# A complex convolution on half-array tiles, with part of the complex product on GpSimd

### What does this kernel compute?

```python
def tno2d(v, g):                       # N = M = 56
    a = jnp.zeros((NUM_HEADS, 2 * N, 2 * M, HEAD_DIM), dtype=g.dtype)
    a = a.at[:, _RI[:, None], _CI[None, :], :].set(g)
    vf = jnp.fft.rfft2(v, s=(2 * N, 2 * M), axes=(2, 3))
    af = jnp.fft.rfft2(a, axes=(1, 2))
    y = jnp.fft.irfft2(vf * af[None], s=(2 * N, 2 * M), axes=(2, 3))
    return y[:, :, :N, :M, :]
```

### What was edited?

- The matrices of both height transforms are laid out on parts of the PE array. `image_h` uses four 64 x 64 tiles: rows 0 or 64 for four channels each, columns 0 or 64 for the real and the imaginary part. The channels' padding from 56 to 64 is gone from `conv_in`.
- `back_w` writes its real part to partitions 0 to 56 and its imaginary part to 64 to 120, one channel at a time. `back_h` then contracts over both in one matmul for four channels; two such matmuls stand on the two column halves.
- ScalarE copies x_half in one piece, and copies y_sb, which VectorE did before.
- GpSimd adds the two cross products (the imaginary part); `terms` has two buffers. VectorE makes the cross products first.
- TensorE's order is back_w(n), back_h(n-1), image_h(n+3), image_w(n+2).

```diff
...
-    t.V = dram("conv_in", (BATCH, SIDE, EXP, PADW))
+    t.V = dram("conv_in", (BATCH, SIDE, EXP, SIDE))
...
-        v_sb = [sb(f"v_sb{n}", [128, 2, ROWS, PADW]) for n in range(2)]
+        v_sb = [sb(f"v_sb{n}", [128, 2, ROWS, SIDE]) for n in range(2)]
...
+    HC = CC // 2
...
-        v_in = [sb(f"v_in{n}", [HK, CC * PADW]) for n in range(2)]
-        x_half = [sb(f"x_half{n}", [120, CC // 2, 2, NF]) for n in range(2)]
-        terms = sb("terms", [NFFT, 4, PC])
+        v_in = [sb(f"v_in{n}", [64 + SIDE, HC * SIDE]) for n in range(2)]
+        x_half = [sb(f"x_half{n}", [64 + SIDE, 2, HC * NF]) for n in range(2)]
+        terms = [sb(f"terms{n}", [NFFT, 4, PC]) for n in range(2)]
         prod = [sb(f"prod{n}", [NFFT, 2, PC]) for n in range(2)]
-        q_half = sb("q_half", [2 * NF, CC // 2, 2, SIDE])
-        y_sb = [sb(f"y_sb{n}", [2 * SIDE, CC // 2, SIDE]) for n in range(2)]
-        ps_x, ps_q, ps_y = psum("ps_x"), psum("ps_q"), psum("ps_y")
+        q_half = sb("q_half", [64 + NF, CC, SIDE])
+        y_sb = [sb(f"y_sb{n}", [64 + SIDE, HC, SIDE]) for n in range(2)]
+        ps_x, ps_q, ps_y = psum("ps_x", (128, 2, 512)), psum("ps_q"), psum("ps_y")
         ps_z = [[psum(f"ps_z{m}{n}") for n in range(2)] for m in range(2)]
...
             def image_h(n, b):
-                pe.wait_ge(v_loaded[b % 2], (n - b) * 8 + (b // 2 + 1) * 16)
+                pe.wait_ge(v_loaded[b % 2], (n - b) * 16 + (b // 2 + 1) * 32)
                 pe.wait_ge(x_half_r, n + 1)
-                for c in range(CC // 2):
-                    last = pe.matmul(ps_x[0:120, c * 2 * NF:(c + 1) * 2 * NF], v_in[b % 2][:, c * 2 * PADW:c * 2 * PADW + 120], k.fwd_h[:],
-                                     start=True, stop=True)
+                pe.sem_inc(x_seen, 1)
+                for c in range(HC):
+                    for r in range(2):
+                        rows = slice(64 * r, 64 * r + SIDE)
+                        for ri in range(2):
+                            last = pe.matmul(ps_x[64 * ri:64 * ri + SIDE, r, c * NF:(c + 1) * NF], v_in[b % 2][rows, c * SIDE:(c + 1) * SIDE],
+                                             k.fwd_h[rows, ri * NF:(ri + 1) * NF], start=True, stop=True)
                 last.then_inc(x_ps, 1)
             def image_w(n, b):
                 pe.wait_ge(x_half_r, n + 2)
                 pe.wait_ge(terms_r, n + 1)
                 for x in range(2):
-                    last = pe.matmul(ps_z[b % 2][x][0:NFFT, 0:PC], k.fwd_w[:, x, :], x_half[b % 2][:].rearrange("p c a f -> p (c a f)"), start=True, stop=True)
+                    last = pe.matmul(ps_z[b % 2][x][0:NFFT, 0:PC], k.fwd_w[:, x, :], x_half[b % 2][:].rearrange("p r x -> p (r x)"), start=True, stop=True)
                 last.then_inc(z_ps, 1)
             def back_w(n, b):
-                pe.wait_ge(prod_r, n * 2 + 4)
-                for c in range(CC // 2):
+                pe.wait_ge(prod_r, n + 2)
+                pe.wait_ge(prod_i_r, n + 3)
+                pe.wait_ge(q_r, n + 1)
+                for c in range(CC):
                     for x in range(2):
-                        last = pe.matmul(ps_q[0:2 * NF, c * NFFT:(c + 1) * NFFT], prod[b % 2][:, x, c * 2 * NF:(c + 1) * 2 * NF],
-                                         k.inv_w[:, x, :], start=(x == 0), stop=(x == 1))
+                        for ri in range(2):
+                            last = pe.matmul(ps_q[64 * ri:64 * ri + NF, c * SIDE:(c + 1) * SIDE], prod[b % 2][:, x, c * NF:(c + 1) * NF],
+                                             k.inv_w[:, x, ri * SIDE:(ri + 1) * SIDE], start=(x == 0), stop=(x == 1))
                 last.then_inc(q_ps, 1)
             def back_h(n):
-                pe.wait_ge(q_r, n + 1)
+                pe.wait_ge(q_r, n + 2)
                 pe.wait_ge(y_r, n + 1)
-                for x in range(2):
-                    last = pe.matmul(ps_y[0:2 * SIDE, 0:CC // 2 * SIDE], k.inv_h[:, x, :], q_half[:, :, x, :],
-                                     start=(x == 0), stop=(x == 1))
+                for a in range(2):
+                    last = pe.matmul(ps_y[64 * a:64 * a + SIDE, 0:HC * SIDE], k.inv_h[:], q_half[:, a * HC:(a + 1) * HC, :].rearrange("p c w -> p (c w)"),
+                                     start=True, stop=True)
                 last.then_inc(y_ps, 1)
...
+            def body(c):
                 for b in range(BATCH):
                     n = c * BATCH + b
                     back_w(n, b)
+                    if b or not isinstance(c, int) or c:
+                        back_h(n - 1)
+                    if inside(c, b + 3):
+                        image_h(n + 3, (b + 3) % BATCH)
                     if inside(c, b + 2):
                         image_w(n + 2, b + 2)
-                    back_h(n)
-                    if inside(c, b + 3):
-                        image_h(n + 3, b + 3)
             chunks(pe, body)
+            back_h(NCC * BATCH - 1)
...
             def copy_x(n, b):
                 act.wait_ge(x_ps, n + 3)
-                for a, lo in ((0, 0), (1, 64)):
-                    for x, to in ((0, 0), (1, 64)):
-                        src = ps_x[lo:lo + SIDE, 0:PC].rearrange("p (c x f) -> p c x f", x=2, f=NF)[:, :, x]
-                        last = act.activation(x_half[b % 2][to:to + SIDE, :, a], src, ACT.Copy)
-                last.then_inc(x_half_r, 1)
+                act.activation(x_half[b % 2][:], ps_x[0:64 + SIDE, :, 0:HC * NF], ACT.Copy).then_inc(x_half_r, 1)
+            def copy_q(n):
+                act.wait_ge(q_ps, n + 1)
+                act.wait_ge(y_ps, n)
+                act.activation(q_half[:].rearrange("p c w -> p (c w)"), ps_q[0:64 + NF, 0:CC * SIDE], ACT.Copy).then_inc(q_r, 1)
+            def copy_y(c, b):
+                act.wait_ge(y_ps, c * BATCH + b + 1)
+                act.wait_ge(y_stored[b % 2], c * (BATCH * 16) + (b // 2 + 1) * 32)
+                act.activation(y_sb[b % 2][:].rearrange("p c w -> p (c w)"), ps_y[0:64 + SIDE, 0:HC * SIDE], ACT.Copy).then_inc(y_r, 1)
             def store(c, b):
                 act.wait_ge(y_r, c * BATCH + b + 2)
-                dst = t.Y[b, bass.ds(c * CC, CC), :].rearrange("(c a) (h w) -> a h c w", a=2, w=SIDE)
-                for x in range(2):
-                    act.dma_start(dst[x], y_sb[b % 2][x * SIDE:(x + 1) * SIDE]).then_inc(y_stored[b % 2], 16)
...
                     n = c * BATCH + b
-                    act.wait_ge(q_ps, n + 1)
-                    act.activation(q_half[:].rearrange("p c r w -> p (c r w)"), ps_q[0:2 * NF, 0:CC // 2 * NFFT], ACT.Copy).then_inc(q_r, 1)
+                    last = b or not isinstance(c, int) or c
+                    copy_q(n) if last else first_q()
+                    if last:
+                        copy_y(*before(c, b))
                     if inside(c, b + 3):
                         copy_x(n + 3, b + 3)
-                    if b:
-                        store(c, b - 1)
-                store(c, BATCH - 1)
+                    if last:
+                        store(*before(c, b))
...
+        @block.gpsimd
+        def _(pool):
+            def add(n, b):
+                pool.wait_ge(cross_r, n + 1)
+                pool.wait_ge(z_ps, n + 1)
+                pool.tensor_tensor(prod[b % 2][:, 1, :], terms[b % 2][:, 2, :], terms[b % 2][:, 3, :], ALU.add).then_inc(prod_i_r, 1)
+            def body(c):
+                for b in range(BATCH):
+                    add(c * BATCH + b, b)
+            chunks(pool, body)
         @block.vector
         def _(dve):
-            dve.sem_inc(y_r, 1)
+            for ps in (ps_x, ps_q, ps_y):
+                dve.memset(ps[:], 0.0).then_inc(cleared, 1)
             dve.sem_inc(terms_r, 2)
-            dve.sem_inc(prod_r, 2)
+            dve.sem_inc(prod_r, 1)
+            dve.sem_inc(prod_i_r, 2)
             def multiply(n, b, c):
                 dve.wait_ge(z_ps, n + 1)
-                dve.wait_ge(prod_r, n * 2 + 2)
-                for x, s, z in ((0, 0, 0), (1, 1, 1), (2, 0, 1), (3, 1, 0)):
-                    last = dve.tensor_tensor(terms[:, x, :], k.spec[0:NFFT, s, bass.ds(c * CC, CC), :].rearrange("p c f -> p (c f)"),
+                dve.wait_ge(prod_i_r, n + 1)
+                for x, s, z in ((2, 0, 1), (3, 1, 0), (0, 0, 0), (1, 1, 1)):
+                    last = dve.tensor_tensor(terms[b % 2][:, x, :], k.spec[0:NFFT, s, bass.ds(c * CC, CC), :].rearrange("p c f -> p (c f)"),
                                              ps_z[b % 2][z][0:NFFT, 0:PC], ALU.mult)
+                    if x == 3:
+                        last.then_inc(cross_r, 1)
                 last.then_inc(terms_r, 1)
                 dve.wait_ge(terms_r, n + 3)
-                dve.tensor_tensor(prod[b % 2][:, 0, :], terms[:, 0, :], terms[:, 1, :], ALU.subtract).then_inc(prod_r, 1)
-                dve.tensor_tensor(prod[b % 2][:, 1, :], terms[:, 2, :], terms[:, 3, :], ALU.add).then_inc(prod_r, 1)
-            def copy_y(c, b):
```

(104 more changed lines are left out.)

### What does the profiler show before the change?

How to read it: one execution, slowest core, us unless ns; L and a number is a source line. 1 busy time by engine, 2 the same in 40 slices (tenths; PEclk the granted TensorE clock), 3 DMA queues, 4 the chain that set the end, 5 groups by cost and what they waited for, 6 DMA issues and landing times. The chain is left out here.

```text
span 3452.1 us, 106112 instructions
## 1 busy us (share of the span) xinstructions
PE 3105.7 (90%) x44337; PEld 2447.4 (71%) x44337; DVE 2082.8 (60%) x3843; ACT 1465.4 (42%) x3353; POOL 276.3 (8%) x169
## 2 busy tenths in 40 slices
PE   5686989999999999999999897788988988989887
PEld 4463379777777777777778443577877777777777
DVE  4452532677777777777777575555555555555553
ACT  3464442434343434343343343454544444444441
POOL 0000020000000000000000023111111111111111
PEclk7787889999999999999999998899999999999999
DMA  6876000011111111111111795655655565555552
GB/s 141 244 229 198 1 1 1 21 43 45 42 45 42 44 44 42 44 43 45 42 45 43 305 392 236 107 82 89 109 85 104 88 105 106 92 102 93 100 84 53
DMA packets 997859, 326.10 MB, mean 94 GB/s; under 512 B 859612, under 2 KB 969867, under 8 KB 992395
## 3 DMA queue, kind: packets, MB, share of 16 engines
q1 hardware_dynamic: 674706, 173.46, 24.3%
q10 hardware_dynamic: 322809, 147.46, 15.4%
HBM read 161.40 MB, written 159.42 MB: 93 GB/s over the span
## 5 line engine op out<-in xcount | busy, mean ns | idle before, releaser
L783 ACT ACTIVATE x_half<-ps_x 56x228 f32<-56x228 f32 x1024 | 366.4, 358 | 705.2 <-PE ps_x L729 696.3
L819 DVE TENSOR_TENSOR terms<-spec,ps_z 112x456 f32<-112x456 f32 x1024 | 572.5, 620 | 17.1 <-PE ps_z L737 12.6
L737 PE MATMUL ps_z<-x_half,fwd_w 120*112 120x456 f32 x1024 | 457.9, 570 | 1.0
L744 PE MATMUL ps_q<-inv_w,prod 112*114 112x112 f32 x4096 | 451.1, 263 | 1.5 <-DVE prod L824 1.5
L744 PEld LDWEIGHTS ps_q<-inv_w,prod 112*114 112x114 f32 x4096 | 430.1, 180 | 2.6 <-DVE prod L824 2.6
L1159 PE MATMUL ps_l<-q_mixed,k_blocks 32*64 32x64 f32 x12544 | 232.1, 221 | 74.5 <-issue 72.6
L830 DVE COPY y_sb<-ps_y 112x224 f32<-112x224 f32 x256 | 100.2, 392 | 298.4 <-PE ps_y L752 298.4
L1110 POOL TENSOR_TENSOR k_blocks<-k_mixed,same_of 128x896 f32<-128x896 f32 x112 | 193.3, 1726 | 1068.9 <-ACT k_mixed L1253 1068.9
L1159 PEld LDWEIGHTS ps_l<-q_mixed,k_blocks 32*64 32x64 f32 x12544 | 207.1, 134 | 91.3 <-issue 81.7
L729 PEld LDWEIGHTS ps_x<-fwd_h,v_in 96*120 96x120 f32 x2048 | 257.5, 186 | 13.0 <-DMA v_in<-conv_in 5.4
L729 PE MATMUL ps_x<-fwd_h,v_in 96*120 96x114 f32 x2048 | 257.7, 269 | 6.7 <-DMA v_in<-conv_in 5.0
(11 more groups left out here) (139 smaller groups left out, 4450.5 us busy)
## 6 DMA issues: line engine op xcount, KB each, us to landing
conv_in<-v_sb ACTq DMA_DIRECT2D x112, 256.0 KB, 3.3
v_in<-conv_in SPq DMA_DIRECT2D x256, 112.0 KB
qk_heads<-st_qk ACTq DMA_DIRECT2D x56, 476.0 KB, 4.6
qk_rows<-qk_heads SPq DMA_DIRECT2D x56, 476.0 KB, 6.7
conv_out<-y_sb ACTq DMA_DIRECT2D x512, 49.0 KB
y<-conv_out SPq DMA_DIRECT2D x8, 1792.0 KB, 13.2
x_in<-in_x SPq DMA_DIRECT2D x8, 1568.0 KB, 9.6
shortcut<-short ACTq DMA_DIRECT2D x8, 1568.0 KB, 6.2
```

The source lines that it names most:

```text
L737: last = pe.matmul(ps_z[b % 2][x][0:NFFT, 0:PC], k.fwd_w[:, x, :], x_half[b % 2][:].rearrange("p c a f -> p (c a f)"), start=True, stop=True)
L744: last = pe.matmul(ps_q[0:2 * NF, c * NFFT:(c + 1) * NFFT], prod[b % 2][:, x, c * 2 * NF:(c + 1) * 2 * NF], k.inv_w[:, x, :], start=(x == ...
L783: last = act.activation(x_half[b % 2][to:to + SIDE, :, a], src, ACT.Copy)
L819: last = dve.tensor_tensor(terms[:, x, :], k.spec[0:NFFT, s, bass.ds(c * CC, CC), :].rearrange("p c f -> p (c f)"), ps_z[b % 2][z][0:NFFT, ...
```

### How fast was the old version?

| | |
|---|---|
| median of 3 runs | 3455.01 us (3449.85 to 3470.73) |
| the profiled execution's own time | 3453.9 us |
| its span in the profile | 3452.1 us |
| busy: TensorE, weight loads, VectorE, ScalarE, GpSimd | 90%, 71%, 60%, 42%, 8% |
| VectorE in the convolution: product (L819), difference (L823), copy (L830), ns of one | 620, 633, 392 |
| ScalarE: copy of a piece of x_half (L783), of q_half (L799), ns of one | 358, 544 |
| granted TensorE clock in the windows 1000 to 1300, 1300 to 1600 and 1600 to 1900 us | 1.00 |

### Did it help?

Run time went down by 3.6%.

The changed kernel takes 3331.03 us (median of 4 runs, 3327.41 to 3338.59); the kernel before, run beside it, 3452.43 us. The ratio is 0.9641, with a 95% interval of 0.9607 to 0.9675: 121 us or 3.6% faster. The profiled execution's span is 3325.7 us.

What follows compares the result with a forecast made beforehand. The prediction took TensorE as the convolution's bound, 4.94 us an image. Its terms 1.6, 1.9, 0.55 and 0.45 us gave 4.5 to 4.55 us, 0.4 us less, 100 us over 256 images: 3355 us (3295 to 3440).

Steps and rivals of the forecast that it cites:

- four terms: TensorE's time per convolution image: forward width transform 1.6 us, inverse width 1.9, forward height 0.55, inverse height 0.45.
- VectorE, ScalarE and GpSimd are hidden: In the convolution, VectorE's 4.1 us, ScalarE's 2 us and GpSimd's 0.9 us sum stay behind TensorE; moving work shortens nothing.
- The height transforms shrink: TensorE, per convolution image: forward height transform 0.55 us against 0.84, inverse height transform 0.45 us against 0.76.
- The inverse width transform (`back_w`) grows by 0.2 us: TensorE, per convolution image: 64 records instead of 16 over two tiles, 30 ns each, 1.9 us against 1.72.
- The forward width transform (`image_w`) stays at 1.6 us: TensorE, per convolution image: the forward width transform keeps its 1.6 us.
- The way to the other side: Forward height tiles overlap only two at once, 34.6 ns a record: image 5.35 us, kernel about 3560 us; slower, chance 0.10.

### Why was the prediction right?

The prediction was 3355 us (3295 to 3440), 100 us less; measured were 3331.03 us, 121 us less. Its four terms add up to 4.50 us an image, which is 0.44 us less than before and would be 113 us; it went on with 0.4 us. So 13 of the 21 us by which the total is short went in rounding, and not in a term.

**The main cause.** In the convolution TensorE was never idle: an image took 4.94 us and takes 4.48 us now, 118 of the 121 us over 256 images. The gain is in the two height transforms, `image_h` with 0.27 us and `back_h` with 0.28 us less an image; the forward width transform `image_w` gives 0.09 us of it back. It comes from matmuls that run beside each other on parts of the array where a part of the array idled before, or held zeros. Taken back one at a time in the changed kernel: with the old backward transforms the image takes 4.64 us (3380.71 us), with the old forward height transform 4.76 us (3411.05 us). So in the changed kernel, with its order and its loop, the forward tiles are worth 0.28 us an image and the backward ones 0.16 us, together 0.44 of the 0.46 us. What the new order does for the old, whole-array groups was not run by itself. That it is the running side by side that pays is shown for the inverse width transform `back_w`, whose two column halves lay the data out for the new `back_h`: with the same 32 matmuls ordered column half after column half the image takes 5.99 us and the kernel 3713.48 us. For the height transforms it follows from their prices: at 0.86 ns a column, 57 columns take 49 ns to stream, and `image_h` pays 18 ns a record; the four records of `back_h`, 224 columns each, would stream 0.77 us one after another, and the group takes 0.48 us. The Trainium skill says in "TensorEngine Tiling (Array Packing)", section Key Properties, that tiles work independently, so that their weight loads and matmuls can run in parallel; the trace agrees, with 27 ns a record in pairs against some 50 ns alone.

**VectorE, ScalarE and GpSimd are hidden, so moving work among them shortens nothing.** Right. With the sum and the copy of y_sb back on VectorE, the kernel takes 3332.06 us and the image 4.48 us. ScalarE's merged copy of x_half and the second buffer of `terms` were not taken back alone; TensorE waited for neither engine in the steady images before or after. GpSimd's sum was put at 0.9 us, by scaling a product of twice the columns; it took 1.16 us. It stayed off the path.

**The height transforms shrink.** Right in size: `image_h` from 0.84 to 0.57 us (predicted 0.55), `back_h` from 0.76 to 0.48 us (predicted 0.45). The rate was read from the attention stage, whose small matmuls already stood on tiles: 34.6 ns a record on two column halves, 18.5 ns on four row tiles. `image_h`, on 64 x 64 tiles, pays 0.57/32 = 18 ns.

**The inverse width transform (`back_w`) grows by 0.2 us.** This term was mis-sized: predicted 1.9 us against 1.72, measured 1.72 in both. I had charged 11 ns of overhead for each of its 64 records on top of the streamed columns, so (48 + 11)/2 = 30 ns; it cost 27 ns. The run with the column halves one after the other shows the same: a record alone cost 50 ns, where 48 + 11 make 59. The 11 ns had been fitted to the whole-array groups, and a record on a tile paid little of it.

**The forward width transform (`image_w`) stays at 1.6 us.** A small miss: 1.71 us up to the start of the next group. The weight loads show what happens there. In the whole-array kernel the next group's weights start loading 0.38 us ahead of its first matmul; after the change the first weight load of `back_w` starts together with its first matmul, after an idle time of 0.68 us. This is the timeline of the changed kernel, and after it that of the run with the old, whole-array `back_w`:

```profile
1302.30 0.27 PEld L728 LDWEIGHTS ps_z<-x_half,fwd_w 120*112 120x112 f32 x2
1302.30 1.78 PE L728 MATMUL ps_z<-x_half,fwd_w 120*112 120x456 f32 x4
...
1303.15 0.18 PEld L728 LDWEIGHTS ps_z<-x_half,fwd_w 120*112 120x112 f32 x1 [0.20 <-issue]
1304.01 1.76 PEld L738 LDWEIGHTS ps_q<-inv_w,prod 112*57 112x57 f32 x64 [0.68 <-issue]
1304.01 1.89 PE L738 MATMUL ps_q<-inv_w,prod 112*57 112x56 f32 x64
```

```profile
1302.84 0.18 PEld L737 LDWEIGHTS ps_q<-inv_w,prod 112*114 112x114 f32 x1 [0.21 <-issue]
1303.22 1.76 PE L737 MATMUL ps_q<-inv_w,prod 112*114 112x112 f32 x16
```

With the old forward height transform back in the changed kernel, `image_w` takes 1.62 us although the weights of `back_w` come as late (0.68 us idle). There its own weights load 0.10 us ahead of its first matmul (from 1303.48 and 1303.58 us), while in the changed kernel both start at 1302.30 us. So `image_w` pays some 0.09 us for each of its two ends at which weights are not loaded ahead; this is read from four arrangements, not from a run made for it.

The two misses, -0.18 and about +0.1 us, partly cancelled.

**What the prediction did not see: in the old order and the old loop, the backward tiles lose time.** It has no term for the new order of TensorE's groups, nor for the loop, whose pass holds 8 images where the one before held 16. The backward tiles put alone into the old kernel, with its order (`back_w`, `image_w`, `back_h`, `image_h`: tiles and whole array in turn) and its loop over 16 images, made it slower, 3522.81 us against 3459.47 us beside it. With the loop cut to 8 images per pass they took 3494.12 us; with the new order too (and the other engines' share moved) 3411.05 us, faster than before. So the same matmuls, with `image_h` over the whole array, cost 5.08 us an image when groups on tiles and groups over the whole array alternate, and 4.76 us when the ones on tiles stand together. The Trainium skill has a rule for this in "TensorEngine Tiling (Array Packing)", section Key Properties: changing the tiling mode, and not just the tile, drains TensorE. The trace agrees in kind: the weights of the first matmul behind such a border are not loaded ahead. The 0.32 us is lost where groups meet: `back_w` lasts 1.89 us in either order, but the next group starts 1.82 us after its start in the one and 1.72 us in the other. Up to the next start, `image_w`, `image_h` and `back_h` take 0.10, 0.09 and 0.04 us more in the alternating order. A single price for each stretch of tile groups between whole-array groups did not fit the four arrangements that were run, so what a change of tiles costs by itself stays open. That the order matters as much when `image_h` is on tiles too, as in the changed kernel, was not run.

**The loop.** The backward tiles alone, with 16 images per pass, also left TensorE standing for 1.2 to 1.7 us once a pass. The instruction queue moved 144 packets from 700 to 1700 us there, and none with 8 images per pass, where the gaps were gone.

**The way to the other side** was that the four tiles of `image_h` overlap no further than two and short matmuls cost 34.6 ns a record, so 5.35 us an image. It didn't come: 18 and 27 ns.

### What carries over to other kernels?

Where TensorE is the bound and its matmuls use half of the array, look for a stage of the same kernel that already runs on tiles and take the price of a record from it: interleave the tiles matmul by matmul, and count records as well as columns. Put the groups on tiles next to each other in the engine's order, because alternating them with whole-array groups cost more here (0.32 us an image) than the smaller part of the change brought (0.16 us). Relief of engines that TensorE hides brings nothing. A loop body that holds many more instructions after the change should be looked at for gaps that only "issue" explains, and its instruction queue for packets that keep coming while the loop runs.

### What did the runs show of the hardware that was not expected?

- A group on half-array tiles between whole-array groups is dear: 5.08 us against 4.76 us an image for the same matmuls in another order (with work of the hidden engines moved as well).
- A loop pass with 1280 matmul records left TensorE standing for 1.2 to 1.7 us at a time, 13 times and 19.1 us in all from 640 to 1760 us, and at times stretched the groups behind; with 640 records per pass there was none, and the kernel was 29 us faster (3494.12 against 3522.81 us). The queue that carries instructions moved 144 packets from 700 to 1700 us in the first and none in the second. That the loading of the code makes the gaps is likely, but was not shown apart.
- Records of 56 columns on two column halves in turn went at 27 ns each, and at some 50 ns with the halves one after the other: the order inside the group decides.
- GpSimd's time doesn't scale with its columns: its float32 sum of 456 elements per partition took 1162 ns and its product of 896 took 1727 ns. If the two operations cost the same for a column, some 0.58 us is fixed (an estimate from these two).
